# State-space scan and expert FFN in one kernel: weighted states summed in chains of up to four by adding DMAs instead of in pairs

## What was changed

The weighted states are summed in two interleaved chains: state s is added to by state s - 2 with a DMA on POOL, unless s is 0 or 1 modulo 8, so a chain has up to four states. PE transposes only the ends of the chains (s = 6, 7, 14, 15, 22, 23, 28, 29) and, as before, the last two states by themselves. There are 22 such DMAs (15 before), and a link waits until the one before it in its chain has landed. hc has six slots instead of four. On DVE both scans of a state come ahead of both products. On ScalarE the tanh comes first in the loop, and the two decays behind it. The skip term D * x is added to states 1 and 17 instead of 4 and 20, its coefficients are loaded earlier, and the work on the second batch's delta moves by a loop.

```diff
@@ -47,10 +47,18 @@
 WARM = 16
 
 
-PAIRS = S // 2 - 1
-HS = 4
-
-SKIP = (4, N + 4)
+
+
+CHAIN = 8
+LINKS = [s for s in range(S - 2) if s % CHAIN > 1]
+ENDS = [s for s in range(S - 2) if s % CHAIN >= CHAIN - 2 or s >= S - 4]
+HS = 6
+
+SKIP = (1, N + 1)
+
+
+def links_upto(s):
+    return sum(i <= s and i % 2 == s % 2 for i in LINKS)
 
 
 def whole(k):
@@ -194,7 +202,7 @@
         hc_ready = sem("hc_ready")
         y_done = sem("y_done")
         summed = sems("summed", 2)
-        pair_done = sem("pair_done")
+        chain_done = sem("chain_done")
         skip_ready = sem("skip_ready")
         skip_in = sem("skip_in")
         y_final = sem("y_final")
@@ -293,6 +301,7 @@
             load_w(0)
             sp.dma_start(wdt_s[:, :, :], wdt).then_inc(wdt_in, 16)
             sp.dma_start(A[:, :], alog).then_inc(alog_in, 16)
+            sp.dma_start(dsk[:, :], dskip).then_inc(dsk_in, 16)
             for m in range(1, 4):
                 load_w(m)
             save_rows(0)
@@ -305,7 +314,6 @@
             load_c(2)
             for m in range(5, WS):
                 load_w(m)
-            sp.dma_start(dsk[:, :], dskip).then_inc(dsk_in, 16)
             for k in range(1, NF):
                 s = k - 1
                 if s + 3 < S:
@@ -364,12 +372,14 @@
                     pool.wait_ge(down_done, k - 1)
                 pool.tensor_tensor(units(hid, k), units(ag, k), units(qs, k), ALU.mult).then_inc(hid_ready, 1)
 
-            def add_pair(p):
-                pool.wait_ge(hc_ready, KC * 2 * (p + 1))
-                if 2 * p in SKIP:
-                    pool.wait_ge(skip_in, 16 * (SKIP.index(2 * p) + 1))
-                pool.dma_start(hc[:, (2 * p + 1) % HS, :, :], hc[:, 2 * p % HS, :, :], accum_op=ALU.add)\
-                    .then_inc(summed[p % 2], 16)
+            def add_link(s):
+                pool.wait_ge(hc_ready, KC * (s + 1))
+                if links_upto(s) > 1:
+                    pool.wait_ge(summed[s % 2], 16 * (links_upto(s) - 1))
+                if s - 2 in SKIP:
+                    pool.wait_ge(skip_in, 16 * (SKIP.index(s - 2) + 1))
+                pool.dma_start(hc[:, s % HS, :, :], hc[:, (s - 2) % HS, :, :], accum_op=ALU.add)\
+                    .then_inc(summed[s % 2], 16)
 
             def add_delta():
                 pool.wait_ge(soft_ready, KC + 1)
@@ -405,14 +415,14 @@
                 for m in range(3, CHUNKS):
                     if (m == k + 2 if m < WS else k == first_k(m) - 2):
                         low_w(m)
-                if k == 9:
+                if k == 10:
                     add_delta()
-                if k == 11:
+                if k == 12:
                     make_u()
                 if k - 1 in SKIP:
                     add_skip(SKIP.index(k - 1))
-                if k % 2 == 0 and k // 2 <= PAIRS:
-                    add_pair(k // 2 - 1)
+                if k - 1 in LINKS:
+                    add_link(k - 1)
                 hidden(k)
 
         @block.scalar
@@ -554,27 +564,25 @@
             high_w(3)
             normalise(TB, TB + 2)
             for k in range(1, NF):
+                tanh(k)
+                if k == 1:
+                    normalise(TB + 2, NT)
                 if k < S:
                     decay(k, 0)
                 if k == 7:
                     gates(1)
+                    take_z(0)
+                if k < S:
+                    decay(k, 1)
                 for m in range(WS, CHUNKS):
                     if first_k(m) - 2 == k:
                         high_w(m)
-                tanh(k)
-                if k == 1:
-                    normalise(TB + 2, NT)
+                if k < 4:
+                    high_w(k + 3)
+                if k in SKIP:
+                    skip(SKIP.index(k))
                 if k == 4:
                     turned_x(1)
-                if k == 7:
-                    take_z(0)
-                if k < S:
-                    decay(k, 1)
-                if k < 4:
-                    high_w(k + 3)
-                if k + 1 in SKIP:
-                    skip(SKIP.index(k + 1))
-                if k == 4:
                     high_x(1)
                 if k == 5:
                     copy_proj()
@@ -584,6 +592,7 @@
                     take_z(1)
                 if k == 8:
                     soft_exp_both()
+                if k == 9:
                     soft_log_both()
                     act.preload_act_table_set("exp_and_others")
             act.wait_ge(y_final, 2 * NB)
@@ -687,8 +696,10 @@
                 dve.wait_ge(scanned, KC * s + kc + 1)
                 if kc == 0:
                     dve.wait_ge(c_in[s % 3], 16 * (s // 3 + 1))
-                    if s >= HS:
-                        dve.wait_ge(pair_done, s // 2 - 1)
+                    if s - HS in ENDS:
+                        dve.wait_ge(chain_done, ENDS.index(s - HS) + 1)
+                    elif s >= HS:
+                        dve.wait_ge(summed[s % 2], 16 * links_upto(s - HS + 2))
                 dve.tensor_tensor(hc[:, s % HS, kc, :], ps[:, DA + kc, :], cc[:, s % 3, :], ALU.mult)\
                    .then_inc(hc_ready, 1)
 
@@ -719,7 +730,7 @@
                 dve.tensor_tensor(units(hid, k), units(ag, k), units(qs, k), ALU.mult).then_inc(hid_last, 1)
 
             def finish(b):
-                dve.wait_ge(pair_done, N // 2 if b == 0 else PAIRS)
+                dve.wait_ge(chain_done, sum(s < N * (b + 1) for s in ENDS))
                 if b:
                     dve.wait_ge(y_done, 2)
                 last = max(k for k in range(NF) if FFN[k][1] == b)
@@ -757,8 +768,10 @@
                 if s < S:
                     for kc in range(KC):
                         scan(s, kc)
+                    for kc in range(KC):
                         weigh_h(s, kc)
-                        if k == 5:
+                    if k == 5:
+                        for kc in range(KC):
                             low_x(1, kc)
                 else:
                     finish(0)
@@ -880,11 +893,11 @@
                                      is_transpose=True, start=False, stop=True, skip_group_check=True)
                 return last
 
-            def turn_pair(p):
-                pe.wait_ge(summed[p % 2], 16 * (p // 2 + 1))
+            def turn_chain(s):
+                pe.wait_ge(summed[s % 2], 16 * links_upto(s))
                 for kc in range(KC):
-                    last = turn(2 * p + 1, kc)
-                last.then_inc(pair_done, 1)
+                    last = turn(s, kc)
+                last.then_inc(chain_done, 1)
 
             def turn_y(s):
                 for kc in range(KC):
@@ -919,7 +932,6 @@
                 down(k - 2)
             turn_x(1)
             down(3)
-            turn_pair(0)
             for k in range(5, NF):
                 up(k)
                 if whole(k):
@@ -930,9 +942,9 @@
                     turn_gates(1)
                     full_rank(1, 0)
                 down(k - 1)
-                if k % 2 == 0 and k // 2 - 2 < PAIRS:
-                    turn_pair(k // 2 - 2)
-                if 2 * PAIRS <= k - 1 < S:
+                if k - 3 in ENDS:
+                    turn_chain(k - 3)
+                if S - 2 <= k - 1 < S:
                     turn_y(k - 1)
                 if k == 5:
                     project_x(1)
```

## The program it belongs to

```python
delta = softplus(x_dbl[..., :64] @ W_dt.T + b_dt)        # x_dbl = x @ W_xproj.T
dA = exp(delta[..., None] * A)                           # A = -exp(A_log), 16 states
BX = delta[..., None] * Bmat[:, :, None, :] * x[..., None]
def step(h, inp):
    dA, bx, c = inp
    h = dA * h + bx
    y = jnp.einsum('bdn,bn->bd', h, c)
    return (h, y)
y = scan(step) + D * x
out = x + y + (moe(xn) + sigmoid(xn @ Wsg) * swiglu_shared(xn))
```

## The kernel as it stood

| what | value |
|---|---|
| time, median of 3 runs | 201.38 us (201.22 to 201.64) |
| the profiled execution | 201.49 us, span 199.0 us |
| PE busy | 187.0 us (94%) |
| DVE busy | 180.2 us (91%) |
| POOL busy | 158.2 us (80%) |
| ACT busy | 96.5 us (49%) |
| granted PE clock | 1.0 of full speed in all slices |
| first and last product hc, start | 23.3 and 186.1 us |
| adding DMAs hc<-hc | 15, of 512 KB |
| POOL's waits for ag before hid | 12.0 us in all, 11 times |
| ACT's waits for hc before a decay | 67.7 us in all, 38 times |

### One profiled run, no edit

The page is one execution under the profiler, slowest core; times in us unless marked ns, Lnnn a source line. Parts: engine busy times, 40 slices in busy tenths (PEclk is TensorE's granted clock), DMA queues, the critical chain, the costliest instruction groups (busy, mean ns, idle before and its releaser), DMA issues. The chain is left out here.

```text
span 199.0 us, 2790 instructions
## 1 busy us (share of the span) xinstructions
PE 187.0 (94%) x874; PEld 147.2 (74%) x874; DVE 180.2 (91%) x265; ACT 96.5 (49%) x155; POOL 158.2 (80%) x113
## 2 busy tenths in 40 slices
PE   7689989799999999999999999999799999998983
PEld 2337767576877888787878888888588888886772
DVE  1889999999999979998999999999699999999952
ACT  2499865763446953443435446444243434433110
POOL 1145899999587969999989898996998989996200
PEclk9999999999999999999999999999999999999999
DMA  5924945658763798999794949599838394823033
GB/s 179 344 76 162 392 162 147 170 143 182 192 121 105 128 297 219 297 319 244 192 255 151 250 142 242 154 253 254 165 92 214 112 212 111 201 44 71 3 105 105
DMA packets 17480, 35.86 MB, mean 180 GB/s; under 512 B 2105, under 2 KB 4474, under 8 KB 17466
## 3 DMA queue, kind: packets, MB, share of 16 engines
q1 hardware_dynamic: 14202, 25.73, 40.3%
q0 software_dynamic: 2720, 9.44, 25.4%
q10 hardware_dynamic: 544, 0.52, 0.8%
HBM read 24.80 MB, written 1.18 MB: 131 GB/s over the span
## 5 line engine op out<-in xcount | busy, mean ns | idle before, releaser
L683 DVE TENSOR_TENSOR_SCAN ps<-ps,bx 128x512 f32<-128x512 f32 x64 | 78.2, 1222 | 2.5 <-POOL bx L351 2.5
L351 POOL TENSOR_TENSOR bx<-u,bb 128x1024 f32<-128x1024 f32 x31 | 78.8, 2542 | 0.0
L516 ACT ACTIVATE ps<-delta,A 128x512 f32<-128x512 f32 x64 | 44.3, 692 | 69.0 <-DVE hc L692 67.7
L871 PE MATMUL ps<-w_r,hid 128*128 128x256 f32 (+1 forms) x272 | 64.8, 381 | 3.0 <-POOL hid L365 2.3
L871 PEld LDWEIGHTS ps<-w_r,hid 128*128 128x128 f32 (+1 forms) x272 | 50.9, 189 | 13.6 <-issue 6.0
L827 PE MATMUL ps<-xh,wg_h 128*128 128x512 f32 x132 | 56.7, 429 | 2.1 <-DVE ag L712 0.9
L365 POOL TENSOR_TENSOR hid<-ag,qs 128x512 f32<-128x512 f32 (+1 forms) x33 | 47.7, 1444 | 12.4 <-DVE ag L712 12.0
L827 PE MATMUL ps<-xl,wg_h 128*128 128x512 f32 x132 | 52.1, 395 | 0.0
L827 PE MATMUL ps<-xh,wg_l 128*128 128x512 f32 x132 | 52.1, 395 | 0.0
L692 DVE TENSOR_TENSOR hc<-ps,cc 128x512 f32<-128x512 f32 x64 | 44.2, 691 | 2.4 <-PE ps L879 0.2
L827 PEld LDWEIGHTS ps<-xh,wg_h 128*128 128x128 f32 x132 | 24.8, 188 | 9.7 <-issue 5.0
(11 more groups left out here) (75 smaller groups left out, 85.0 us busy)
## 6 DMA issues: line engine op xcount, KB each, us to landing
bb<-rows SPq DMA_DIRECT2D x32, 256.0 KB, 4.5
cc<-rows SPq DMA_DIRECT2D x32, 256.0 KB, 4.2
hc<-hc POOLq DMA_DIRECT2D x15, 512.0 KB, 5.8
w_r<-w SPq DMA_DIRECT2D x17, 384.0 KB, 5.8
hc<-soft POOLq DMA_DIRECT2D x2, 512.0 KB, 6.8
out<-xt SPq DMA_DIRECT2D x3, 256.0 KB, 2.2
xt<-x SPq DMA_DIRECT2D x1, 512.0 KB, 4.8
delta<-soft POOLq DMA_DIRECT2D x1, 512.0 KB, 6.2
```

The source lines that it names most:

```text
L351: pool.tensor_tensor(bx[:, s % 2, :, :], u[:, :, tokens(b)], bs[:, None, :].to_broadcast([P, KC, L]), ALU.mult).then_inc(bx_ready, KC)
L516: act.activation(ps[:, DA + kc, :], delta[:, kc, tokens(b)], ACT.Exp, scale=A[:, kc * N + n:kc * N + n + 1]).then_inc(dA_ready, 1)
L683: dve.tensor_tensor_scan(ps[:, DA + kc, :], ps[:, DA + kc, :], bx[:, s % 2, kc, :], 0.0, ALU.mult, ALU.add).then_inc(scanned, 1)
L871: last = pe.matmul(acc(b)[:, j, :], units(hid, k)[:, j * P:(j + 1) * P], w_r[0:rows_used, m % WS, 2 * KC * P:], start=first and j % 2 == 0 ...
```

## Forecast, written ahead of the run

The prediction took DVE and PE as both full and limiting each other, so it counted only PE's smaller gain: 5.5 us less POOL's 2.1 us gives 3.4 us, so 198.0 us, range 194.5 to 202.5.

## Timing with the edit

Change in run time: +5.5%.

The changed kernel takes 212.28 us (median of 4 runs, 212.11 to 213.81) against 201.51 us before: a ratio of 1.055, 95% interval 1.0497 to 1.0603. It is 5.5% slower, where 198.0 us was forecast.

The account below looks back on a forecast made before the run.

Parts of the forecast that it names:

- Tanh ahead of the decays should cost nothing: ScalarE's loop: the new order costs nothing, as the decays still have two FFN products of DVE to hide behind.
- The DVE loop: DVE's scans and products: with both scans first, each scan followed after about 1.13 us instead of 1.26, 0.26 us less per loop.
- the 8.1 us in all: DVE: the forecast saving of 0.26 us per loop taken over 31 loops.
- the two gains: DVE's 8.1 us and PE's 5.5 us: not added, since the engines limit each other; only PE's smaller one counted.
- PE's transposes: PE: seven groups of eight transposes go, 1.04 us each, 7.3 us at most, counted as 5.5 us for overlap.
- POOL's price: POOL: 22 summing DMAs instead of 15, each holding it 0.61 us, 4.3 us more, of which about 2.1 charged.
- The step that hid half of it behind POOL's waits: POOL: its 12.0 us of waits for ag hide part of the 4.3 us; half charged, about 2.1 us.
- The forecast's strongest way to be slower, landings past two loops: DMA: seven more 512 KB transfers push landings past two loops (about 10 us), stalling POOL: 204 us; overall chance of slower 0.23.

## Afterwards

### Why the prediction was wrong

The forecast was 198.0 us; the kernel took 212.28, 10.8 us more than the 201.51 before. The main cause is one block of the diff that the prediction had not priced: ScalarE makes wg_h, the high half of a chunk of weights, behind the tanh and both decays instead of ahead of the tanh. With that block alone put back the changed kernel takes 201.91 us, as much as before (ratio 1.0001, interval 0.9987 to 1.0016). With that block alone moved in the kernel before it takes 209.52 us, 7.8 us more.

- "Tanh ahead of the decays should cost nothing": this is the step that failed. It asked only whether the decays come in time for the scans. Behind them in the same queue stands wg_h, and POOL's wg_l, the low half, waits for it. The tanh itself is not to blame: it stays ahead of the decays in the run with wg_h put back. With wg_h late, POOL waited 21.2 us in all for wg_h (9.5 before), with the product hid and the scans' drive bx behind that wait. The Trainium skill (Perfetto Trace Analysis, Tensor Engine Instruction) says that ScalarE, DVE and GpSimd take their queues strictly in order; the trace agrees: POOL stood idle for 0.58 to 2.37 us ahead of wg_l with other work queued behind it.
- The delay does not stay where it arises, since it closes a ring: wg_l, hid, then on one branch bx, the scans and the products, on the other PE's projections and the tanh; both lead to the decays, and behind them come wg_h and the next wg_l, two loops later. Most of its turns take some 10.8 us, where two loops took 9.84 us before, and a turn still takes 10.78 us when POOL has one DMA issue less (pair sums in place of the chains); so an engine with less work was no faster.
- The DVE loop: forecast 0.26 us shorter, measured 0.29 us (4.63 us against 4.92). This size was right where nothing holds DVE up, but the 8.1 us in all did not come: some loops were longer than before even ahead of the ring, and the lead of 1.1 us at state 12 came from the logarithm that left the loop of state 8 (4.62 us instead of 6.45). With wg_h early and pair sums in place of the chains, PE was busy for all of 20 us and two loops took 9.92 us, so the new DVE order by itself gained nothing while PE was full; the prediction was right not to add the two gains.
- PE's transposes: 56 fewer of 136, as forecast. But their gain of 5.5 us needed PE to be the limit, and behind state 12 it was not: it was busy for 16.21 of the 20 us from 80 to 100, where it had been for 19.84.
- POOL's price was too low in one term. An issue of an adding DMA holds POOL for some 0.81 us by the ends of the records, not 0.61 us from start to start; seven make 5.7 us and not 4.3. The step that hid half of it behind POOL's waits had no waits left to use in the loops that got two links: with wg_h early, two loops with two links and a wg_l take 10.20 us, with POOL never idle, 0.36 us more than before. This, and the loop into which the change moved the multiply u for the second batch's delta (7.29 us instead of 5.63, also on POOL), are the longer loops that the trace shows where the forecast gain is missing with wg_h early. Moving u back did not help (202.16 us): the loop that it left became 1.60 us shorter and the one that it came to 1.47 us longer. In the changed kernel u and the late wg_h met in that loop, which took 9.20 us; how much u adds to the loss there was not measured apart.
- The forecast's strongest way to be slower, landings past two loops, was not the one: landings in the changed kernel took 6.1 us in the median and 8.0 at most, and two loops never less than 9.2, so no link waited for the one before it.
- The chains themselves: with wg_h early, pair sums in place of chains take 203.15 us (201.11 to 204.71) against 201.91 with chains; the intervals of their ratios, 0.9993 to 1.0064 and 0.9987 to 1.0016, overlap. With wg_h late they take 209.28 us against 212.28. So the chains added some 3 us to the loss in the presence of the ring, and nothing that can be told from zero without it. Two turns of the ring, 12.35 and 11.66 us against 10.78 and 10.79 with pair sums, differ by 2.4 us; why they are longer with the chains was not tested.

What stays open: whether the gain of the shorter DVE loops would show with POOL relieved by 0.36 us or more for two loops. No run took work off POOL while the chains were kept.

### What to carry to other kernels

When a block of instructions is moved in an engine's queue, look at every instruction that it passes and at who waits for each, not only at the one that the move is meant for. A wait that comes back to itself over several engines sets the time by its length; engines with less work then only wait longer, and the mark is a wait that recurs in turn after turn, often of the same length. Before work is moved to an engine, add up its whole loop: three engines were within 5% of each other here before the change (PE and DVE full at 9.84 us for two loops, POOL at 9.38, which is 9.88 from one wg_l's end to the next less 0.50 of idle time).

### What the runs showed of the hardware

POOL's records start before the one ahead has ended when work is queued: a hid of 1.28 us reads 1.57 us behind one DMA issue, 1.89 behind two, and up to 2.75 in the kernel with the early wg_h, while the ends stay 1.3 us behind the end ahead. So POOL's sum of busy time is too large where it is full, and a cost is read from end to end. The end-to-end cost of an issue, 0.81 us, is borne out by whole turns: with POOL never idle, two loops with two links took 10.20 us, where POOL's work with one had been 9.38. The issue's record, 0.87 us, is not the transfer, which lands in the median 6.1 us after the issue; the Trainium skill (Perfetto Trace Analysis, DMA Instruction — SWDGE (GPSIMD)) says that the record's end is that of the descriptors' making and not of the data's moving. The trace agrees in that the landing comes long after the record's end; what POOL does during the record no run shows.

With pair sums and the early wg_h, after PE had waited 2.43 us, three matmuls in a row took 1.28 to 1.38 us from the first's start to the next three's instead of 0.70: the lower of its two clock levels, 1.2 instead of 2.4 GHz, for some 3 us (0.83 granted as the mean of 85 to 95 us). In the changed kernel the same came after a wait of 3.79 us for hid in the loop of state 12 (0.83 from 90 to 100 us).
